# Two edge layers of a graph kernel: register tables read in fours, one-hots finished in fours, sorting products moved to the back half of a batch

## The chip, the cores and the metric

The kernel runs on one core of a Trainium2 chip. The metric is the device time of one execution in microseconds; lower is better. Three runs of the kernel before stand beside one profiled execution of it.

## What is computed

The reference is a small graph network on 50,000 nodes of 256 features, with two layers that each add their result to x. There are 50,000 edges; `src` and `dst` come in sorted by `dst`.

```python
def _L0_gnn_ref(x, edge_index, edge_type, weight, bias):
    row, col = (edge_index[0], edge_index[1])
    xt = jnp.einsum('ni,rio->rno', x, weight)
    messages = xt[edge_type, col]
    out = jax.ops.segment_sum(messages, row, num_segments=num_nodes)
    return jax.nn.relu(out + bias)
def _L1_gnn_ref(feat, W_self, W_neigh, src, dst):
    h_self = feat @ W_self
    h_neigh = feat @ W_neigh
    h_sparse = _maxk(h_neigh, MAXK)
    msg = h_sparse[src]
    summed = jax.ops.segment_sum(msg, dst, num_segments=n)
    deg = jax.ops.segment_sum(jnp.ones((src.shape[0],), dtype=feat.dtype), dst, num_segments=n)
    neigh = summed / jnp.maximum(deg, 1.0)[:, None]
    return h_self + neigh
h = jnp.maximum(_layernorm(x, axis=-1), 0.0)
x = x + _L0_gnn_ref(h, edge_index, edge_type_8, L0_gnn_weight, L0_gnn_bias)
h = jnp.maximum(_layernorm(x, axis=-1), 0.0)
x = x + _L1_gnn_ref(h, L1_gnn_W_self, L1_gnn_W_neigh, src, dst)
```

## The kernel before, in words

The program is written out by hand for five engines: TensorE (PE), VectorE (DVE), ScalarE (ACT), GpSimd (POOL) and SyncE (SP, which only issues transfers). Each has its own instruction stream, and they meet at counting semaphores. There are four stretches.

**Opening (to about 320 us).** Edges are grouped by relation, so that each tile of 128 edges has one weight matrix.

**First edge layer (about 320 to 1763 us).** It runs over 100 batches of four tiles of 128 edges. For each batch POOL gathers rows of x (L651), DVE takes their statistics (L883) and makes the masks that join edges with the same target (L910, L937), ACT takes the root (L1209) and normalises (L1203), PE folds (L1384), multiplies with the relation's weights and adds what the tile before it hands over (L1441, L1452), ACT evicts the message (L1221), and POOL adds it to the sums in memory (L663). PE's order within a batch is written out in `edge0_body`: for each of the four tiles j, a fold of batch b, a product of batch b-1, a degree count, and a quarter of some sorting work. ACT's order in `edge0_step` is: evict 0, turn, evict 1, evict 2, then root and normalise of the batch two further on, turn, evict 3. So the root of a batch stands in ACT's queue behind the eviction of tile 2, and DVE waits for that root at L892 before it goes on.

The sorting work prepares the second edge layer and is spread over the same batches by `PHASES`: 13 batches "hist" (8 of them count, L1403), 27 "rank" (25 chunks of 16 tiles, L1417, and two to drain), 56 "sort" (7 tiles each, L1429), and 5 "rest" with none. In a batch DVE makes the one-hots of a chunk last (`hist_hots`, `rank_hots`, `sort_hots`), after the batch's own work. PE waits for them at j = 0:

```python
def sort_place(c, p, j):
    if j == 0:
        pe.wait_ge(sort_hot, c + 1)
    for t in range(j * CC // B, (j + 1) * CC // B):
```

In the rank phase SP also loads two broadcast rows for each chunk (512 and 392 KB).

**Node stretch (about 1815 to 3115 us).** Both dense products of layer two and the top 32 of each row, over 98 batches. The change leaves it alone. Between it and the first layer stands a short stretch in which DVE works out small tables for the second edge layer (L1110 to L1126).

**Second edge layer (about 3138 to 3802 us).** The sorted edges (392 tiles of 128) are merged with 392 blocks of 128 nodes in 784 steps: each step adds one tile's rows into one block. For each step ACT makes a one-hot in two operations, an Abs (`near_step`, L1315) and a Relu (`hot_step`, L1321), PE multiplies it with a tile of gathered rows (L1539), and DVE scales the product and adds it to the block, which lies in SBUF (L1187). POOL gathers tiles into a ring of 16 (L722), SP loads and stores the blocks in groups of four (L582, L596). PE may be eight steps ahead of DVE (eight PSUM banks), ACT eight ahead of PE (`HOTS`).

Which ring slot and which block a step uses is not known when the program is built; PE and DVE read it from tables in SBUF into registers, once for a group of 16 steps: PE 20 words (L1527), DVE 32 words (L1172). SP and POOL read one word (L594) and four words (L745) for their own waits, and PE one word for each product of the first layer (L1434).

```python
def add_steps(i):
    _, words = nc.values_load_multi_w_load_instructions(
        place[0:1, bass.ds(i, 1), :].rearrange("o g w -> o (g w)"), engines=[mybir.EngineType.DVE],
        min_val=0, max_val=(YR - 1) * D, skip_runtime_bounds_check_because=KNOWN_WORDS)
    for k in range(GROUP):
        if k % HALF_GROUP == 0:
            last = nc.s_assert_within(words[GROUP + k + HALF_GROUP - 1], 0, TILES - 1)
            dve.wait_ge(y_ready, last // B + 1)
        dve.wait_ge(steps1, i * GROUP + (k + 1))
```

Of the kernel before, what the change touches and what calls it, by code (L numbers as in the profile page):

```python
# [51 lines left out]
QUARTERS = 4  # L52
HI = 98
# [90 lines left out]
def graph_layers(nc, x, src, dst, etype, w_rel, bias, w_self, w_neigh, out):  # L144
# [7 lines left out]
    with ctx:  # L152
# [145 lines left out]
        starts_pad = sb("starts_pad", [P, SLOTS - TILES, 2 * LO], F16)  # L298
# [13 lines left out]
        RC, RCHUNKS = 16, 25  # L312
# [34 lines left out]
        place = view(zone_b, 0, [STEPS1 // GROUP, 2 * GROUP], I32)  # L347
        fetch = view(zone_b, 2 * STEPS1, [STEPS1 // GROUP, GROUP + QUARTERS], I32)
# [5 lines left out]
        HOTS = 8  # L354
        near = view(zone_c, 0, [4, P])
        hot1 = view(zone_c, 4 * P, [HOTS, P])
        YR = 32
        YG = YR // B
        y = view(zone_c, 12 * P, [YR, D])
# [262 lines left out]
        def _(pool):  # L622
# [4 lines left out]
            nc.gpsimd.memset(starts_pad[:, :, :], 0.0)  # L627
# [133 lines left out]
        def _(dve):  # L761
# [348 lines left out]
            def grouped(row):  # L1110
                return row.rearrange("o (g s) -> o g s", s=GROUP)

            last_of_quarter = grouped(tile_of[0:1, :])[:, :, GROUP // QUARTERS - 1:GROUP:GROUP // QUARTERS]
            v.tensor_scalar(fetch[0:1, :, GROUP:], last_of_quarter, float(TILES - 1), float(RING), ALU.min, ALU.add)
            v.tensor_copy(place[0:1, :, GROUP:], grouped(node_of[0:1, :]))
            v.tensor_copy(path_i[0:1, 0, :], tile_of[0:1, :])
            link(v.tensor_scalar(path_i[0:1, 1, :], node_of[0:1, :], 0.0, None, ALU.add))
            link(v.tensor_scalar(path_i[0:1, 0, :], path_i[0:1, 0, :], RING - 1, None, ALU.bitwise_and))
            link(v.tensor_scalar(path_i[0:1, 1, :], path_i[0:1, 1, :], YR - 1, None, ALU.bitwise_and))
            v.tensor_scalar(fetch[0:1, :, 0:GROUP], grouped(path_i[0:1, 0, :]), float(D), None, ALU.mult)  # L1120
            link(v.tensor_scalar(place[0:1, :, 0:GROUP], grouped(path_i[0:1, 1, :]), float(D), None, ALU.mult))
# [49 lines left out]
            def add_steps(i):  # L1171
                _, words = nc.values_load_multi_w_load_instructions(  # L1172
                    place[0:1, bass.ds(i, 1), :].rearrange("o g w -> o (g w)"), engines=[mybir.EngineType.DVE],
                    min_val=0, max_val=(YR - 1) * D, skip_runtime_bounds_check_because=KNOWN_WORDS)
                nodes = [nc.s_assert_within(w, 0, TILES - 1, skip_runtime_bounds_check_because=KNOWN_WORDS)
                         for w in words[GROUP:]]
                for k in range(GROUP):
                    to, node = y_cols[:, bass.ds(words[k], D)], rdeg[:, bass.ds(nodes[k], 1)]
                    if k % HALF_GROUP == 0:
                        last = nc.s_assert_within(words[GROUP + k + HALF_GROUP - 1], 0, TILES - 1)  # L1180
                        dve.wait_ge(y_ready, last // B + 1)  # L1181
                    dve.wait_ge(steps1, i * GROUP + (k + 1))  # L1182
                    if k == 0:
                        wait_from(dve, summed, i * GROUP, i, 1)
                    else:
                        mine = dve.lower_val(i * GROUP + k)
                    ins = v.scalar_tensor_tensor(to, bank[k % 8][:, 0:D], node, to, ALU.mult, ALU.add)  # L1187
                    if k > 0:
                        ins._wait_ge(summed, mine)
                    ins.then_inc(summed, 1)  # L1190
# [7 lines left out]
        def _(act):  # L1198
# [113 lines left out]
            def near_step(s, k):  # L1312

                wait_from(act, hot1_done, s - 3, s, 4)
                nc.scalar.activation(near[:, k % 4, :], iota_f[:, 0:P], ACT.Abs, bias=minus_key[:, bass.ds(s, 1)]  # L1315
                                     ).then_inc(near1, 1)

            def hot_step(s, k):
                wait_from(act, steps1, s - HOTS + 1, s, HOTS)
                act.wait_ge(near1, s + 1)  # L1320
                nc.scalar.activation(hot1[:, k % HOTS, :], near[:, k % 4, :], ACT.Relu, bias=ones[:, 0:1], scale=-1.0  # L1321
                                     ).then_inc(hot1_done, 1)

            near_step(0, 0)
            for s in range(HOTS):
                near_step(s + 1, s + 1)
                hot_step(s, s)
            with act.Fori(1, STEPS1 // HOTS - 1) as i:
                for k in range(HOTS):
                    near_step(i * HOTS + (k + 1), k + 1)  # L1330
                    hot_step(i * HOTS + k, k)
            for s in range(STEPS1 - HOTS, STEPS1):
                if s + 1 < STEPS1:
                    near_step(s + 1, s + 1)
                hot_step(s, s)
# [3 lines left out]
        def _(pe):  # L1339
# [57 lines left out]

            def hist_count(c, p, j):
                if j == 0:
                    pe.wait_ge(hist_hot, c + 1)  # L1400
                    wait_from(pe, hist_out, c - 1, c, 2)
                for t in range(j * HC // B, (j + 1) * HC // B):
# [5 lines left out]
            def rank_choose(c, p, j):  # L1408
                if j == 0:
                    pe.wait_ge(rank_hot, c + 1)  # L1410
                    wait_from(pe, rank_own, 4 * (c - 1), c, 2)
                for t in range(j * RC // B, (j + 1) * RC // B):
                    if isinstance(c, int) and c * RC + t >= TILES:
# [8 lines left out]
            def sort_place(c, p, j):  # L1422
                if j == 0:
                    pe.wait_ge(sort_hot, c + 1)
# [141 lines left out]
```

## Time and profile before

| what | value |
|---|---|
| three runs | 3809.34, 3813.48, 3813.64 us; median 3813.48 |
| profiled execution, its own time | 3807.38 us |
| its span | 3805.7 us |
| busy shares of the span | PE 71%, DVE 84%, ACT 56%, POOL 58% |
| granted TensorE clock, mean | 0.882 |

A line of a group of instructions gives line, engine, operation, output and input, count, then the busy time with the mean of one, then the idle time of the engine just before them and what ended it. A line of the waits gives the total, the number of times and the longest. In a timeline a line is one instruction or a run of equal ones (x16), with its start, its length and, in brackets, the idle time ahead of it. The name that ends an idle time is inferred. Instructions that only handle registers, waits and branches are not counted as busy, so an engine that loads registers looks idle; they show up when one asks for their line, with shortest, median and longest duration in ns.

### The profile page before, as it was taken

The numbers are of one execution on the slowest core, as the hardware profiler recorded it, in microseconds if no ns is written. First come the engines' busy times: TensorE is split into PE (matmuls) and PEld (weight loads), VectorE is DVE, ScalarE is ACT, GpSimd is POOL, SyncE is SP. The second block draws the span as 40 slices with busy tenths as digits, with TensorE's granted clock in tenths as the row PEclk, the third lists the DMA queues.
The fourth block names the chain that finished last, engine by engine and source line by source line (L and its number), as shares of the span: only waits on it lengthen the run. The fifth ranks groups of instructions, "written<-read, shape, count | busy, mean of one in ns | idle before, by whom it ended". The sixth has DMA issues, their size and how long they took to land. (4 is left out here: it accounts for less than half of the span.)

```text
span 3805.7 us, 67738 instructions
## 1 busy us (share of the span) xinstructions
PE 2699.1 (71%) x10746; PEld 1708.8 (45%) x10747; DVE 3212.1 (84%) x13878; ACT 2123.4 (56%) x6198; POOL 2213.8 (58%) x1536
## 2 busy tenths in 40 slices
PE   2666767667888888886777777777777746776666
PEld 1224655555666666664333333333333324554444
DVE  8998788888888888885899999999999985555555
ACT  3993333323333333333777777677777746777776
POOL 0005876667777777775555555555555535555554
PEclk9997888888999999998988888888888878888888
DMA  9602566666555555554344444444444437777776
GB/s 348 236 0 60 90 136 151 147 145 116 102 101 101 101 101 100 101 101 88 140 157 161 158 156 154 154 159 159 162 156 158 154 123 223 234 235 241 226 234 193
DMA packets 307277, 576.89 MB, mean 152 GB/s; under 512 B 32005, under 2 KB 187944, under 8 KB 307214
## 3 DMA queue, kind: packets, MB, share of 16 engines
q1 hardware_dynamic: 211598, 419.86, 32.8%
q0 software_dynamic: 95616, 156.31, 20.8%
q8 instruction: 25, 0.41, 0.0%
q14 instruction: 38, 0.31, 0.0%
HBM read 317.16 MB, written 258.88 MB: 151 GB/s over the span
## 5 line engine op out<-in xcount | busy, mean ns | idle before, releaser
L1517 PE MATMUL banks<-w,hT 128*128 128x512 f32 x1568 | 834.0, 693 | 194.1 <-ACT hT L1304 194.1
L663 POOL DMA_INDIRECT agg<-msg,sidx x400 | 660.9, 1652 | 227.2 <-issue 118.4
L651 POOL DMA_INDIRECT rows_in<-in_x,gidx x400 | 432.6, 1081 | 435.2 <-DVE gidx L899 305.3
L1539 PE MATMUL banks<-w,zone_c 128*128 x1568 | 467.5, 458 | 232.4 <-issue 106.5
L1187 DVE SCALAR_TENSOR_TENSOR zone_c<-banks,rdeg,zone_c 128x256 f32 x784 | 379.4, 484 | 297.6 <-issue 119.2
L1153 DVE MATCH_REPLACE8 zone_c<-best,zone_c 128x256 f32<-128x256 f32 x1568 | 624.4, 411 | 0.0
L1517 PEld LDWEIGHTS banks<-w,hT 128*128 128x128 f32 x1568 | 339.1, 222 | 632.7 <-issue 520.8
L1148 DVE MAX8 best<-zone_c 128x8 f32<-128x256 f32 x1568 | 548.6, 413 | 4.2
L707 POOL TENSOR_TENSOR zone_c<-msg,zone_c 128x1024 f32<-128x1024 f32 x98 | 232.6, 2374 | 515.0 <-ACT zone_c L1292 515.0
L722 POOL DMA_INDIRECT w<-hs,gidx x392 | 371.2, 947 | 270.0 <-issue 117.4
L1539 PEld LDWEIGHTS banks<-w,zone_c 128*128 128x128 f32 x1568 | 332.1, 227 | 368.2 <-issue 316.2
L1441 PE MATMUL banks<-w,hT 128*128 x1600 | 480.4, 428 | 18.5 <-issue 17.1
L1221 ACT COPY msg<-banks 128x256 f32<-128x256 f32 x400 | 148.0, 370 | 558.0 <-PE banks L1452 477.5
L1384 PE MATMUL banks<-pick,h 128*128 128x128 f32 x1600 | 293.2, 311 | 180.3 <-ACT h L1203 108.8
L1203 ACT ACTIVATE h<-zone_c,shift,rstd 128x256 f32<-128x256 f32 x392 | 203.3, 589 | 332.8 <-DVE shift L1133 332.8
L1321 ACT ACTIVATE zone_c<-zone_c,ones 128x128 f32<-128x128 f32 x784 | 306.0, 390 | 145.7 <-PE banks L1539 74.1
L1384 PEld LDWEIGHTS banks<-pick,h 128*128 128x128 f32 x1600 | 249.7, 213 | 222.8 <-issue 208.4
L1315 ACT ACTIVATE zone_c<-iota_f,minus_key 128x128 f32<-128x128 f32 x784 | 303.5, 387 | 59.3 <-issue 30.1
L1441 PEld LDWEIGHTS banks<-w,hT 128*128 128x128 f32 x1600 | 305.7, 213 | 67.0 <-issue 33.5
L696 POOL TENSOR_SCALAR zone_c<-zone_c 128x1024 f32<-128x1024 f32 x98 | 271.3, 2769 | 60.9 <-DMA zone_c<-agg 59.9
L1452 PE MATMUL banks<-msg,cross 128*128 128x256 f32 x798 | 259.0, 409 | 0.0
L1429 PE MATMUL banks<-zone_c 128*128 128x392 f16 x784 | 170.9, 335 | 118.6 <-DVE zone_c L1041 118.6
(227 smaller groups left out, 4981.1 us busy)
## 6 DMA issues: line engine op xcount, KB each, us to landing
out_rows<-zone_c SPq DMA_DIRECT2D x196, 512.0 KB, 2.6
agg<-bias SPq DMA_DIRECT2D x2, 25344.0 KB, 102.9
zone_c<-agg SPq DMA_DIRECT2D x98, 512.0 KB, 4.9
hs<-zone_c SPq DMA_DIRECT2D x98, 512.0 KB, 3.0
zone_c<-out_rows SPq DMA_DIRECT2D x98, 512.0 KB
rows_in<-in_x SPq DMA_DIRECT2D x97, 512.0 KB, 4.1
keyrow<-key_rows SPq DMA_DIRECT2D x100, 320.0 KB
zone_c<-bucket_rows SPq DMA_DIRECT2D x25, 512.0 KB
```

Of the source, the lines that this page charges most:

```text
L651: pool.indirect_dma_start(out=rows_in[p][:, j, :], out_offset=None, in_=x[:, :], in_offset=bass.IndirectOffsetOnAxis(ap=gidx[p][:, j:j + 1 ...
L663: pool.indirect_dma_start(out=agg[:, :], out_offset=bass.IndirectOffsetOnAxis(ap=sidx[p][:, j:j + 1], axis=0), in_=msg[p][:, j * D:(j + 1) ...
L722: pool.indirect_dma_start(out=ring[:, k, :], out_offset=None, in_=hs[:, :], in_offset=bass.IndirectOffsetOnAxis(ap=gidx1[p][:, k:k + 1], a ...
L1148: last = v.max(best[:, j, :], (work if k else neigh[p])[:, j, :])
L1153: last = v.match_replace(work[:, j, :], best[:, j, :], (work if k else neigh[p])[:, j, :], NEG)
L1187: ins = v.scalar_tensor_tensor(to, bank[k % 8][:, 0:D], node, to, ALU.mult, ALU.add)
L1315: nc.scalar.activation(near[:, k % 4, :], iota_f[:, 0:P], ACT.Abs, bias=minus_key[:, bass.ds(s, 1)]).then_inc(near1, 1)
L1321: nc.scalar.activation(hot1[:, k % HOTS, :], near[:, k % 4, :], ACT.Relu, bias=ones[:, 0:1], scale=-1.0).then_inc(hot1_done, 1)
L1384: last = mm(bank[j // 2][:, k * P:(k + 1) * P], h[p][:, j, c * P:(c + 1) * P], pick[p][j][:, 0:P], start=True, stop=True)
L1441: last = mm(to, hT[p][:, j // 2, k * P:(k + 1) * P], w0[:, bass.ds(rel, 1), c, :].rearrange("k r d -> k (r d)"), start=(c == 0), stop=alon ...
L1517: last = mm(bank[4 + j][:, :], hT[p][:, c, j * P:(j + 1) * P], w1[:, c, :], start=(c == 0), stop=(c == KC - 1))
L1539: mm(bank[k % 8][:, 0:D], hot1[:, k % HOTS, :], ring_cols[:, bass.ds(words[k], D)], start=True, stop=True).then_inc(steps1, 1)
```

## The change

1. Second edge layer: both tables are laid out in rows of four steps. DVE loads nine words every four steps (four block offsets, four block numbers, and the ready count of the fourth block, worked out beforehand) in place of 32 every sixteen; PE loads five in place of 20. DVE checks that blocks have arrived every four steps and not every eight.
2. Second edge layer: ACT makes four Abs, then one Relu over all four (128x512). The one-hot buffers grow from 8 to 16 and those of the Abs from 4 to 8; PE waits for ACT once in four steps.
3. First edge layer: the hist, rank and sort products on PE stand in the second half of a batch (j = 2 and 3), where the wait for DVE's one-hots now is. The rank chunks have 14 tiles in place of 16, so there are 28 in place of 25, and three of the "rest" batches become rank batches. The padding tile `starts_pad` falls away.

```diff
+PLACED = 4
+FETCHED = GROUP // QUARTERS
...
-        RC, RCHUNKS = 16, 25
+        RC, RCHUNKS = 14, 28
...
+        place = view(zone_b, 0, [STEPS1 // PLACED, 2 * PLACED + 1], I32)
+        fetch = view(zone_b, STEPS1 // PLACED * (2 * PLACED + 1), [STEPS1 // FETCHED, FETCHED + 1], I32)
...
-        HOTS = 8
-        near = view(zone_c, 0, [4, P])
+        HOTS, QUAD = 16, 4
+        near = view(zone_c, 0, [2, QUAD, P])
...
+            link(v.tensor_scalar(place[0:1, :, 2 * PLACED:],
+                                 grouped(path_i[0:1, 1, :], PLACED)[:, :, PLACED - 1:PLACED], 2, None,
+                                 ALU.logical_shift_right))
...
+            link(v.tensor_scalar(place[0:1, :, 2 * PLACED:], place[0:1, :, 2 * PLACED:], 1.0, None, ALU.add))
...
             def add_steps(i):
-                _, words = nc.values_load_multi_w_load_instructions(
-                    place[0:1, bass.ds(i, 1), :].rearrange("o g w -> o (g w)"), engines=[mybir.EngineType.DVE],
...
                 for k in range(GROUP):
+                    if k % PLACED == 0:
+                        _, words = nc.values_load_multi_w_load_instructions(
+                            place[0:1, bass.ds(i * (GROUP // PLACED) + k // PLACED, 1), :].rearrange(
+                                "o g w -> o (g w)"), engines=[mybir.EngineType.DVE],
+                            min_val=0, max_val=(YR - 1) * D, skip_runtime_bounds_check_because=KNOWN_WORDS)
...
+                        dve.wait_ge(y_ready, nc.s_assert_within(words[2 * PLACED], 1, NB))
+                    to, node = y_cols[:, bass.ds(words[k % PLACED], D)], rdeg[:, bass.ds(nodes[k % PLACED], 1)]
                     dve.wait_ge(steps1, i * GROUP + (k + 1))
...
+            def near_quad(q, k):
+
+                wait_from(act, hot1_done, q - 1, q, 2)
+                for j in range(QUAD):
+                    last = nc.scalar.activation(near[:, k % 2, j, :], iota_f[:, 0:P], ACT.Abs,
+                                                bias=minus_key[:, bass.ds(q * QUAD + j, 1)])
+                last.then_inc(near1, 1)
+
+            def hot_quad(q, k):
+                wait_from(act, steps1, q * QUAD + (QUAD - HOTS), q, HOTS // QUAD)
+                act.wait_ge(near1, q + 1)
+                nc.scalar.activation(hot1[:, k * QUAD:(k + 1) * QUAD, :], near[:, k % 2, :, :], ACT.Relu,
+                                     bias=ones[:, 0:1], scale=-1.0).then_inc(hot1_done, 1)
...
+            def half(j, n):
+
+                return range((2 * j - B) * n // B, (2 * j - B + 2) * n // B)
...
             def sort_place(c, p, j):
-                if j == 0:
+                if j == B // 2:
                     pe.wait_ge(sort_hot, c + 1)
-                for t in range(j * CC // B, (j + 1) * CC // B):
+                for t in half(j, CC):
...
-                    if phase == "sort":
+                    if j >= B // 2 and phase == "sort":
                         sort_place(c, pc, j)
...
             def merge_steps(i):
...
                 for k in range(GROUP):
-                    if k % (GROUP // QUARTERS) == 0:
-                        pe.wait_ge(arrived, nc.s_assert_within(words[GROUP + k // QUARTERS], 1, TILES + RING))
-                    pe.wait_ge(hot1_done, i * GROUP + (k + 1))
+                    if k % FETCHED == 0:
+                        _, words = nc.values_load_multi_w_load_instructions(
+                            fetch[0:1, bass.ds(i * QUARTERS + k // FETCHED, 1), :].rearrange("o g w -> o (g w)"),
...
+                        pe.wait_ge(arrived, nc.s_assert_within(words[FETCHED], 1, TILES + RING))
+                    if k % QUAD == 0:
+                        pe.wait_ge(hot1_done, i * (GROUP // QUAD) + (k // QUAD + 1))
```

`hist_count` and `rank_choose` are changed in the same way as `sort_place`.

## Rows read from the trace of the kernel before

**Rows 1.** Busy time in stretches: us, PE, PEld, DVE, ACT, POOL, PEclk, DMA share, GB/s.

```profile
512.00:900.00 388.00, 259.31 (x1456) 211.79 (x1456) 332.21 (x2030) 118.56 (x272) 267.13 (x199) 0.82 0.68 146
900.00:1690.00 790.00, 648.93 (x3328) 486.26 (x3324) 693.73 (x3733) 273.15 (x637) 613.38 (x465) 0.95 0.55 101
...
3138.00:3802.00 664.00, 467.12 (x1568) 331.69 (x1567) 379.10 (x784) 484.52 (x1550) 370.90 (x410) 0.85 0.72 227
```

**Rows 2.** Groups of instructions in 3137 to 3802 us, the second edge layer.

```profile
L1539 PE MATMUL banks<-w,zone_c 128*128 x1568 | 467.5, 458 | 232.4 <-issue 106.5 <-DVE zone_c L1187 57.7 <-POOLq L730 43.1
L1187 DVE SCALAR_TENSOR_TENSOR zone_c<-banks,rdeg,zone_c 128x256 f32 x784 | 379.4, 484 | 297.6 <-issue 119.2 <-PE banks L1539 115.4 <-remote 29.8
```

**Rows 3.** Timeline of DVE in 3137 to 3802 us.

```profile
3139.05 0.48 DVE L1187 SCALAR_TENSOR_TENSOR zone_c<-banks,rdeg,zone_c 128x256 f32 x1 [13.71 <-PE banks L1539]
...
3155.24 7.24 DVE L1187 SCALAR_TENSOR_TENSOR zone_c<-banks,rdeg,zone_c 128x256 f32 x14 [2.51 <-PE banks L1539]
...
3339.31 0.48 DVE L1187 SCALAR_TENSOR_TENSOR zone_c<-banks,rdeg,zone_c 128x256 f32 x1 [0.37 <-issue]
...
3485.67 8.28 DVE L1187 SCALAR_TENSOR_TENSOR zone_c<-banks,rdeg,zone_c 128x256 f32 x16 [4.52 <-issue]
...
3794.00 8.28 DVE L1187 SCALAR_TENSOR_TENSOR zone_c<-banks,rdeg,zone_c 128x256 f32 x16 [3.54 <-PE banks L1539]
```

**Rows 4.** Register loads by line: 32, 20, 4 and 1 words; min/median/max ns.

```profile
L1172 DVEq TENSOR_LOAD <-zone_b x49: 685/3174/4018, 3128.1 to 3790.4; - x49
L1527 PEldq TENSOR_LOAD <-zone_b x49: 16/2360/2940, 3128.1 to 3787.3; - x49
L745 POOLq TENSOR_LOAD <-tile_last x24: 317/324/1149, 3154.1 to 3767.5; - x24
L1434 PEldq TENSOR_LOAD <-btype x400: 295/302/712, 336.9 to 1752.3; - x134
```

**Rows 5.** Who waited for whom, 900 to 1690 us, mostly the sort phase.

```profile
PE banks L1429 <- DVE zone_c L1041: 116.3, 55, 3.9
...
DVE rstd L892 <- ACT std L1209: 50.1, 58, 1.9
```

**Rows 6.** Timeline of DVE, 1080 to 1125 us: one line a batch (L903), and its wait at L892.

```profile
1080.44 0.26 DVE L903 COPY lowcol<-low 128x4 f32 x1
...
1087.71 0.18 DVE L892 RECIPROCAL rstd<-std 128x4 f32<-128x4 f32 x1 [1.93 <-ACT std L1209]
...
1094.98 0.26 DVE L903 COPY lowcol<-low 128x4 f32 x1
...
1100.78 0.18 DVE L892 RECIPROCAL rstd<-std 128x4 f32<-128x4 f32 x1 [0.37 <-ACT std L1209]
...
1108.17 0.27 DVE L903 COPY lowcol<-low 128x4 f32 x1
```

**Rows 7.** Timeline of all engines in the same sort batches: POOL and PE.

```profile
1088.94 1.59 POOL L663 DMA_INDIRECT agg<-msg,sidx  x1 [0.30 <-issue]
...
1090.83 1.03 POOL L651 DMA_INDIRECT rows_in<-in_x,gidx  x1 [0.30 <-issue]
...
1095.12 0.51 PE L1429 MATMUL banks<-zone_c 128*128 128x392 f16 x2 [1.98 <-DVE zone_c L1041]
```

**Rows 8.** DVE's waits in 270 to 460 us, the hist phase.

```profile
DVE rstd L892 <- ACT std L1209: 11.1, 8, 3.4
```

**Rows 9.** DVE's waits in 512 to 900 us, the rank phase.

```profile
DVE gidx L927 <- DMA rows_in<-in_x,gidx: 26.4, 21, 4.6
```

**Rows 10.** Timeline of DVE in a rank batch: two of sixteen rank operations.

```profile
614.14 0.35 DVE L1009 SCALAR_TENSOR_TENSOR zone_a<-zone_c,bucket_col,upto 128x128 f16<-128x128 f16 x1
...
614.42 0.35 DVE L1009 SCALAR_TENSOR_TENSOR zone_a<-zone_c,bucket_col,upto 128x128 f16<-128x128 f16 x1
```

**Rows 11.** Timeline of DVE, 1690 to 1763 us: batch starts in the rest phase.

```profile
1698.21 1.40 DVE L883 BATCH_NORM_STATS2 stats<-rows_in 128x6 f32<-128x256 f32 x4
...
1734.67 1.40 DVE L883 BATCH_NORM_STATS2 stats<-rows_in 128x6 f32<-128x256 f32 x4
```

More of the change, by code:

```diff
@@ L1310, in _ @@
             node_over(act)
[L1312 to L1322, printed above, removed]
@@ new lines, in hot_quad @@
+            def hot_quad(q, k):
[3 more added lines that the diff above has]
+                                     bias=ones[:, 0:1], scale=-1.0).then_inc(hot1_done, 1)
+            QUADS, TURN = STEPS1 // QUAD, HOTS // QUAD
+            near_quad(0, 0)
+            for q in range(TURN):
+                near_quad(q + 1, q + 1)
+                hot_quad(q, q)
@@ L1338, in _ @@
+            with act.Fori(1, QUADS // TURN - 1) as i:
+                for k in range(TURN):
+                    near_quad(i * TURN + (k + 1), k + 1)
+                    hot_quad(i * TURN + k, k)
+            for q in range(QUADS - TURN, QUADS):
+                if q + 1 < QUADS:
+                    near_quad(q + 1, q + 1 - (QUADS - TURN))
+                hot_quad(q, q - (QUADS - TURN))
         @block.tensor
@@ L1396, in edge0_degree @@
                     last.then_inc(degrees0, 1)
+            def half(j, n):
+                return range((2 * j - B) * n // B, (2 * j - B + 2) * n // B)
             def hist_count(c, p, j):
-                if j == 0:
+                if j == B // 2:
                     pe.wait_ge(hist_hot, c + 1)
                     wait_from(pe, hist_out, c - 1, c, 2)
-                for t in range(j * HC // B, (j + 1) * HC // B):
+                for t in half(j, HC):
                     last = mm(bank[SORT + p][0:HI, t * LO:(t + 1) * LO], high_hot[p][:, t, :], low_hot[p][:, t, :],
@@ L1408, in rank_choose @@
             def rank_choose(c, p, j):
-                if j == 0:
+                if j == B // 2:
                     pe.wait_ge(rank_hot, c + 1)
                     wait_from(pe, rank_own, 4 * (c - 1), c, 2)
-                for t in range(j * RC // B, (j + 1) * RC // B):
-                    if isinstance(c, int) and c * RC + t >= TILES:
-                        of = starts_pad[0:HI, c * RC + t - TILES, :]
-                    else:
-                        of = starts16[0:HI, bass.ds(c * RC + t, 1), :].rearrange("p t l -> p (t l)")
+                for t in half(j, RC):
+                    of = starts16[0:HI, bass.ds(c * RC + t, 1), :].rearrange("p t l -> p (t l)")
                     last = mm(bank[SORT + p][:, t * 2 * LO:(t + 1) * 2 * LO], high_of[p][0:HI, t * P:(t + 1) * P], of,
@@ L1472, in edge0_body @@
                     edge0_degree(b, p, j)
-                    if phase == "hist" and c < HCHUNKS:
+                    if j >= B // 2 and phase == "hist" and c < HCHUNKS:
                         hist_count(c, pc, j)
-                    if phase == "rank" and inside(c, RCHUNKS):
+                    if j >= B // 2 and phase == "rank" and inside(c, RCHUNKS):
                         rank_choose(c, pc, j)
-                    if phase == "sort":
+                    if j >= B // 2 and phase == "sort":
                         sort_place(c, pc, j)
```

61 lines of the change are left out of this document (18 added, 43 removed).

## The prediction

> **What bounds the kernel now.** I read the busy time by stretches first, to see which engine is full where; then the groups and DVE's timeline in the second edge layer; then the register loads by their lines; last the waits and timelines of the first edge layer. The change touches three stretches [rows 1]: rank (388 us, DVE busy 332), sort (790 us, DVE 694), and the second edge layer (664 us, DVE only 379, PE 467, ACT 485).
>
> In the last, no engine is full, so the question is who makes the others wait. DVE's adds come in runs of sixteen that take 8.28 us, 0.52 each, with no break inside, and ahead of a run stands an idle time of about 4 us [rows 3]. PE could not feed such runs if it were behind. The break stands where DVE reads its 32 words: that load takes 3.17 us in the median [rows 4]. There are 48 of these breaks, from the one at 3155.24 (2.51 us) to the one at 3794.00 (3.54 us); their mean is 3.89 us, their sum 187 us [rows 3]. Of DVE's idle 298 us [rows 2] that is by far the most: 13.7 us lie ahead of the first add [rows 3], 28 us are the regular gap of 0.036 between adds (0.52 less 0.484), and some 69 us are single stalls, among them 23 gaps of up to 0.37 us where PE at its lower clock level was late [rows 3]. Names on the idle time differ from break to break (issue, PE); the place does not. So **DVE alone sets the second edge layer**: 784 x 0.52 = 407, plus loads, plus some 70.
>
> In the sort phase DVE starts a batch after 14.5 us (1080.44 to 1094.98) or after 13.2 (1094.98 to 1108.17); the long one holds a wait of 1.93 us for ACT's root, the short one 0.37 [rows 6]. The root stands in ACT's queue behind the eviction of tile 2, that behind PE's product, and PE waits in tile 0 for the one-hots that DVE makes last: 116 us in 55 batches [rows 5]. It is a loop: DVE waits for ACT, ACT for PE, PE for DVE.
>
> **First edge layer.** *Sort.* Moved to tiles 2 and 3, PE's wait no longer stands ahead of the products of tiles 0 to 2, so the eviction of tile 2 is early in every batch and DVE's wait falls to what the round trip costs, 0.37 us: 50.1 - 58 x 0.37 = **-29 us** [rows 5, 6]. What is late next is POOL: a gather and an add cost 1.03 + 0.30 + 1.59 + 0.30 = 3.22 us, four of them 12.9 a batch [rows 7], just under DVE's 13.1; so there is no more to gain behind it. Queued behind the moved wait are the fold, product and sorting of tile 3; its message is evicted after ACT's normalisation as now, and POOL reaches it last.
> *Hist.* The same loop: 11.1 - 8 x 0.37 = 8 at most [rows 8]; I take **-6**.
> *Rank.* A chunk loses two of sixteen operations at 0.28 us (614.14 to 614.42) [rows 10], and about 0.1 us in the mask that shrinks with it: 0.65 us of a batch of 388/25 = 15.5 [rows 1]. But there are 28 such batches, and three rest batches that took 36.5 us (1698.21 to 1734.67) [rows 11] go. Now: 25 x 15.5 + 36.5 = 424. Afterwards 28 x 14.85 = 416 if DVE sets the pace, 28 x 15.5 = 434 if the gathers that DVE also waits for (26 us in 21 batches [rows 9]) do. SP loads 28 smaller pairs of rows in place of 25, the same bytes but for 8 tiles. I take 15.1: 423, **-1**.
> *Small.* Two tiny table operations on DVE between the layers and ACT's first quad, four Abs before the first Relu: **+2** together. The memset that goes is hidden in the opening.
>
> **Second edge layer.** Removed: 48 breaks of 3.89 us, of which 48 x (3.89 - 0.04) = 185 us are beyond the regular gap. Added: 195 breaks around a load of nine words. What such a load costs, the trace does not show. Four words cost 0.32 us (POOL), 20 words 2.36 (PE), 32 words 3.17 (DVE) [rows 4]. Nine 32nds of the last are 0.89, the line between the first two gives 0.96; nine is nearer to four than to 20, and I take 0.92. Around the load: now a break is 3.89 + 0.48 from add to add, less 3.17, so 1.2 us for loop branch, setting up and checks. In the middle of a run five such register instructions fit into one 0.52 us slot without a trace, so I take 0.5 for the three loads inside a group and 1.1 for the one that still crosses the loop. A load begins while the add ahead of it runs, so one slot of 0.52 is hidden each time. That is 147 x (0.92 + 0.5 - 0.52) + 48 x (0.92 + 1.1 - 0.52) = 132 + 72 = 204 against 185: **+19 us**. In general it is 195 x load + 25.
> Ends: at four words' price (0.32) 87, so -98. Above, if words come four at a time, nine words are three trips of 3.17/8 = 0.40, so 1.19: 257, +72. At the full price of 20 words (2.36) it would be 485, +300; that end I leave out of the range, since 12 more words cost only 0.8 and so words do count.
>
> **At nothing.** PE's loads of five words: PE is up to eight steps ahead, 4 us of DVE's work, and has 232 us idle [rows 2]; uncovered, 196 loads at 0.4 would be 78 us. ACT's quads: ACT is busy 485 of 664 [rows 1], up to twelve steps ahead afterwards, and does fewer instructions; a late quad would hold PE, then DVE, but the buffers are twice as deep. DVE's finer check on arrived blocks can only end earlier.
>
> The Trainium skill, "DMA: Bandwidth & Descriptors", section "Latency and other measured facts", states a floor of about 600 ns for a register load, and gives it as the reason to read four values at once. The rows disagree with the figure: one word took 0.30 us and four 0.32 [rows 4]. By that floor, with the slope that the rows have between 20 and 32 words (0.81 / 12 = 0.068 us a word), nine words would cost 0.6 + 9 x 0.068 = 1.21 us, and the layer 195 x 1.21 + 25 = 261 against 185, +76 in place of +19 (an estimate). So the rule, taken at its word, speaks against four loads in place of one; the trace does not bear out its floor.
>
> **Sum:** -29 - 6 - 1 + 2 + 19 = -15 us. On the profiled execution's own 3807.4 that gives 3792; the median of the runs is 6.1 us higher, so **3798 us** on the scale of the runs.
>
> **Rivals.**
> *B, slower: loads go by fours.* One and four words cost the same, 0.30 and 0.32 [rows 4], and 20 and 32 words are 0.47 and 0.40 for each four; so nine words may be three trips, 1.19 us. Then DVE loses 257 us and the layer +72, the whole 3798 + 53 = **3851**. It decides from a mean nine-word load of 1.01 us: there 195 x 1.01 + 25 = 222 = 185 + 37, and the first layer's gain is eaten. For it: the even prices for a four. Against it: the medians of the long loads hold waiting (their range is wide), which may not fall on short ones.
> *C: short loads slip between the transfers.* Long loads may be long because they run into bursts of transfers (the DMA share is 0.72 there [rows 1]). Halfway between four words' price and mine, at 0.62 us a load: 195 x 0.62 + 25 = 146, -39, so 3798 - 58 = **3740**.
> *D: the sort loop keeps its pace.* If POOL's 12.9 us with its own waits is what really sets the mean batch of 790/58 = 13.6 [rows 1], the 29 us stay: 3798 + 29 = **3827**. For it: POOL is busy 613 of 790 and its issue gaps fill most of the rest [rows 1, 7]. Against it: the batches without the ACT wait take 13.1 to 13.2.
> That the change does nothing on ACT is in the forecast already: quads shorten an engine that nobody waits for.
>
> **Numbers.** The forecast has 0.47, with a range of its own of 3775 to 3815 (loads of 0.8 to 1.01); B 0.30, C 0.13, D 0.10. A measurement of this kernel can tell about 0.2%, 7.6 us, from no change, so faster means under 3806, slower over 3821. Faster: C and four fifths of the forecast, 0.51. The same: the rest of the forecast and the near edge of B and D, 0.15. Slower: 0.34. The range takes in the forecast, D, most of B and the near half of C: 3745 to 3852.
>
> **What would show it.** The line of DVE's loads should read 196 times, near 0.9 us, and DVE's runs four adds long with breaks near 1.0; over 1.0 in the load's mean, B is right. The wait at L892 in the sort phase should fall to 0.37 in every batch and batches to 13.1; if batches stay at 13.6 with POOL unbroken, D is. PE's wait for the sorting one-hots should nearly go. I am wrong in kind if after the change DVE's adds wait for PE or ACT inside a run.

## The result, and the profile after

The changed kernel is **slower**: 3973.01 us in the median of eight runs (3971.95 to 3977.22) against 3812.65 for the kernel before on the same chip, a ratio of 1.0432 with a 95% interval of 1.0418 to 1.0445. The forecast was 3798, at most 3852. The profiled execution took 3966.52 us, 159.1 more than that of before (3807.38).

Two points in DVE's timelines split the difference: the start of the last batch of the first edge layer, and the first and last add of the second. The fence is DVE's timeline after (start, length, operation, idle time ahead in brackets).

```profile
320.92 1.40 DVE L883 BATCH_NORM_STATS2 stats<-rows_in 128x6 f32<-128x256 f32 x4
...
1698.21 1.40 DVE L883 BATCH_NORM_STATS2 stats<-rows_in 128x6 f32<-128x256 f32 x4
...
3099.83 0.48 DVE L1189 SCALAR_TENSOR_TENSOR zone_c<-banks,rdeg,zone_c 128x256 f32 x1 [13.57 <-PE banks L1546]
...
3422.22 2.04 DVE L1189 SCALAR_TENSOR_TENSOR zone_c<-banks,rdeg,zone_c 128x256 f32 x4 [2.27 <-issue]
3427.68 2.04 DVE L1189 SCALAR_TENSOR_TENSOR zone_c<-banks,rdeg,zone_c 128x256 f32 x4 [3.41 <-issue]
3432.00 2.04 DVE L1189 SCALAR_TENSOR_TENSOR zone_c<-banks,rdeg,zone_c 128x256 f32 x4 [2.28 <-PE banks L1546]
3435.36 2.04 DVE L1189 SCALAR_TENSOR_TENSOR zone_c<-banks,rdeg,zone_c 128x256 f32 x4 [1.32 <-SPq L588]
```

The last batch of the first layer began at 1734.67 before [rows 11] and begins at 1698.21 now; the first add came at 3139.05 [rows 3] and comes at 3099.83, so 39.2 us were gained up to there. From the first add to the last (3960.9, next fence) the second edge layer takes 861.1 us in place of 662.7 (3139.05 to 3801.8): 198.4 lost. 198.4 - 39.2 = 159.2, which is the whole difference.

Inside the layer DVE's runs are four adds long, as the tables are read, with nothing between the four. The breaks are what is new: about 2.3, 3.4, 2.3 and 1.3 us, in this order, in every group of sixteen, with the short one ahead of step 0. They were forecast near 1.0. The next lines say what fills them: first the groups of PE's products and of the adds in the layer.

```profile
L1546 PE MATMUL banks<-w,zone_c 128*128 x1568 | 546.7, 510 | 344.3 <-DVE zone_c L1189 251.6 <-ACT zone_c L1325 54.5 <-POOLq L730 19.8
L1189 DVE SCALAR_TENSOR_TENSOR zone_c<-banks,rdeg,zone_c 128x256 f32 x784 | 379.4, 484 | 495.8 <-issue 244.9 <-PE banks L1546 206.1 <-SPq L588 23.8
```

Then the register loads, DVE's small register instructions and the adds by their lines (shortest, median, longest in ns; first and last start).

```profile
L1178 DVEq TENSOR_LOAD <-zone_b x196: 846/2068/3618, 3089.0 to 3956.7; - x196
...
L1535 PEldq TENSOR_LOAD <-zone_b x196: 617/1238/2575, 3089.0 to 3947.8; - x196
...
L1189 DVEq FUSED_REGOPS  x784: 80/80/99, 3099.7 to 3960.5; - x196
L1189 DVE SCALAR_TENSOR_TENSOR zone_c<-banks,rdeg,zone_c x784: 483/484/486, 3099.8 to 3960.9; 128x256 f32 x196
```

DVE's idle time went from 297.6 [rows 2] to 495.8 us at the same busy time. A load of nine words takes 2.07 us in the median, 2.09 in the mean, against 0.92 forecast: two thirds of what 32 words took in the median [rows 4]. PE waits 251.6 us for DVE, so DVE still sets the layer. One more thing is to be seen, and will matter: the small register instructions ahead of the adds take 80 ns, 99 at most. In the kernel before the same line was

```profile
L1187 DVEq FUSED_REGOPS  x784: 6/80/719, 3138.9 to 3801.4; - x196
```

so that some took 0.72 us. Call a register instruction slow that takes 0.6 to 0.85 us. Slow ones stand close together, in stretches: often on one engine alone, often on DVE, PE, ACT or SP at the same time, seldom on POOL, and not every register instruction in a stretch is slow. Counted over the five engines in the second layer (loads, waits and the issuing of transfers left out), the kernel before has 296 slow register instructions, the changed one 5. They don't follow TensorE's clock: in the kernel before 27% of them begin while the granted clock is at its lower level (1.2 GHz), where 29% of the layer lies.

In the first edge layer the sort phase went as forecast. This is DVE's wait for the root from 900 to 1690 us, then one line a batch in the sort phase, with the same wait:

```profile
DVE rstd L892 <- ACT std L1211: 21.5, 59, 0.4
```

```profile
1090.05 0.26 DVE L903 COPY lowcol<-low 128x4 f32 x1
...
1095.85 0.18 DVE L892 RECIPROCAL rstd<-std 128x4 f32<-128x4 f32 x1 [0.36 <-ACT std L1211]
...
1103.25 0.27 DVE L903 COPY lowcol<-low 128x4 f32 x1
...
1109.05 0.18 DVE L892 RECIPROCAL rstd<-std 128x4 f32<-128x4 f32 x1 [0.36 <-ACT std L1211]
...
1116.33 0.27 DVE L903 COPY lowcol<-low 128x4 f32 x1
```

The wait is 0.36 in every batch (50.1 us before [rows 5], 21.5 now), and batches take 13.20 and 13.08 where 14.5 and 13.2 alternated [rows 6]. PE's wait for the sorting one-hots fell from 116.3 us [rows 5] to 1.1.

The batch starts at the ends of the phases tell them apart: batches 13 and 40 of the kernel before, where rank and sort begin there, then batches 13 and 43 of the changed one.

```profile
517.21 1.40 DVE L883 BATCH_NORM_STATS2 stats<-rows_in 128x6 f32<-128x256 f32 x4
...
931.27 1.40 DVE L883 BATCH_NORM_STATS2 stats<-rows_in 128x6 f32<-128x256 f32 x4
```

```profile
517.41 1.40 DVE L883 BATCH_NORM_STATS2 stats<-rows_in 128x6 f32<-128x256 f32 x4
...
959.36 1.40 DVE L883 BATCH_NORM_STATS2 stats<-rows_in 128x6 f32<-128x256 f32 x4
```

With the first batch (320.53 before, 320.92 after) and the last (1734.67 and 1698.21), hist took 196.7 us before and 196.5 after, rank with the rest batches 414.1 + 36.5 = 450.5 and 442.0, and sort 766.9 and 738.9.

### The profile page after: what moved, and what is told of

It is laid out like the page before. It is cut to its first block, busy times and chain, and to the rows that moved or that the text cites. A ratio compares the mean times of both kernels' runs of the same rounds, so it can differ in the third digit from the quotient of the medians.

```text
span 3964.8 us, 66223 instructions
## 1 busy us (share of the span) xinstructions
PE 2757.8 (70%) x10738; PEld 1730.0 (44%) x10739; DVE 3210.1 (81%) x13885; ACT 2029.4 (51%) x5610; POOL 2218.8 (56%) x1535
## 4 chain that ended last, share of the span: by engine, by line
DVE 37%; issue 22%; PE 20%; DVEq 12%; DMA 5%; POOL 2%; ACT 1%; POOLq 0%; SPq 0%; ACTq 0%
DVE zone_c L1157 11%; DVEq L1178 9%; PE banks L1447 6%; DVE best L1152 6%; DVE zone_c L1189 6%; DMA agg<-msg,sidx 5%; PE banks L1389 4%; PE banks L1546 3%; PE banks L1458 3%; DVE zone_c L1164 3%; PE banks L1435 2%; DVE zone_c L848 2%; DVE zone_c L850 2%; DVE zone_c L853 1%; PE banks L1397 1%
## 5 line engine op out<-in xcount | busy, mean ns | idle before, releaser
L1546 PE MATMUL banks<-w,zone_c 128*128 x1568 | 546.7, 510 | 344.3 <-DVE zone_c L1189 251.6
L1189 DVE SCALAR_TENSOR_TENSOR zone_c<-banks,rdeg,zone_c 128x256 f32 x784 | 379.4, 484 | 495.8 <-issue 244.9
L651 POOL DMA_INDIRECT rows_in<-in_x,gidx x400 | 432.2, 1080 | 435.7 <-DVE gidx L899 305.3
L1546 PEld LDWEIGHTS banks<-w,zone_c 128*128 128x128 f32 x1568 | 350.4, 246 | 541.0 <-issue 491.9
L1325 ACT ACTIVATE zone_c<-zone_c,ones 128x512 f32<-128x512 f32 x196 | 141.1, 720 | 431.6 <-PE banks L1546 391.8
L1318 ACT ACTIVATE zone_c<-iota_f,minus_key 128x128 f32<-128x128 f32 x784 | 250.2, 389 | 53.1 <-DMA hs<-zone_c 25.8
L701 POOL TENSOR_TENSOR zone_c<-rows_in,zone_c 128x1024 f32<-128x1024 f32 x98 | 233.4, 2381 | 25.0 <-ACT h L1205 16.7
```

Of the source, the lines that this page charges most:

```text
L651: pool.indirect_dma_start(out=rows_in[p][:, j, :], out_offset=None, in_=x[:, :], in_offset=bass.IndirectOffsetOnAxis(ap=gidx[p][:, j:j + 1 ...
L1546: mm(bank[k % 8][:, 0:D], hot1[:, k % HOTS, :], ring_cols[:, bass.ds(words[k % FETCHED], D)], start=True, stop=True).then_inc(steps1, 1)
```

## The experiments

e1 to e4, e5 to e8, e9 to e12 and e13 to e15 ran in four groups, each group beside runs of the kernel before on the same chip. Ratios are against those runs, with 95% intervals.

### Is it the row's start, the place in the loop, or a collision?

The four loads of a group cost 0.85, 2.07, 3.21 and 2.07 us in the median (steps 0, 4, 8, 12); those at steps 4 and 12 are all within 0.1 us, the one at step 0 goes from 0.85 to 1.7. Nine words are 36 bytes, so a row begins 0, 1, 2 or 3 words behind a multiple of four words, in the same order.

**e1** moves DVE's table by one word (PE's by four, which leaves its rows as they were).

```diff
-place = view(zone_b, 0, [STEPS1 // PLACED, 2 * PLACED + 1], I32)
+place = view(zone_b, 1, [STEPS1 // PLACED, 2 * PLACED + 1], I32)
```

> The changed kernel, its table of nine-word rows moved up by one word in its zone; nothing else differs. In the changed kernel DVE's loads before steps 0, 4, 8, 12 of a group take 1.00, 2.07, 3.23, 2.07 us in the mean; the rows there begin 0, 1, 2, 3 words behind a multiple of four words. Theory A (start address): a load is short only where its row begins at a multiple of four words, and goes word by word elsewhere. Then the pattern turns by one: 2.07 at step 0, about 3.2 at step 4, 2.07 at step 8, 0.85 to 1.0 at step 12; the time stays within 15 us of 3973. Theory B (place in the loop): the load behind the loop's branch is short and the ones issued right behind an add are long, whatever the address: 1.00, 2.07, 3.23, 2.07 as before, time within 8 us of 3973. Theory C (collision with transfers and other engines' loads): no fixed pattern follows the address; as B here.

DVE's timeline in e1, one group, steps 4, 8, 12 and 0:

```profile
3446.74 2.04 DVE L1189 SCALAR_TENSOR_TENSOR zone_c<-banks,rdeg,zone_c 128x256 f32 x4 [2.27 <-PE banks L1546]
3452.18 2.04 DVE L1189 SCALAR_TENSOR_TENSOR zone_c<-banks,rdeg,zone_c 128x256 f32 x4 [3.40 <-issue]
3455.27 2.05 DVE L1189 SCALAR_TENSOR_TENSOR zone_c<-banks,rdeg,zone_c 128x256 f32 x4 [1.04 <-issue]
3460.93 2.04 DVE L1189 SCALAR_TENSOR_TENSOR zone_c<-banks,rdeg,zone_c 128x256 f32 x4 [3.62 <-issue]
```

The short break moved from step 0 to step 12, with the row that now begins at a multiple of four words: the loads' medians are 3.17 (step 0), 2.06, 3.19 and 0.85. That is theory A, and neither B nor C. What A had wrong is the 1.1 us on top: it did not turn with the address. It stays at step 8, and the load at step 0, behind the loop's branch, has it as well once it is long. So the time rose to 1.0512 (1.0491 to 1.0533), where A expected no change. What these 1.1 us are stays open; with aligned rows (e2, next) the load at step 8 takes 0.84 us and has them no longer.

**e2** pads the rows of both tables and loads the same words.

```diff
-place = view(zone_b, 0, [STEPS1 // PLACED, 2 * PLACED + 1], I32)
+place = view(zone_b, 0, [STEPS1 // PLACED, 12], I32)[:, :, 0:2 * PLACED + 1]
-fetch = view(zone_b, ..., [STEPS1 // FETCHED, FETCHED + 1], I32)
+fetch = view(zone_b, ..., [STEPS1 // FETCHED, 8], I32)[:, :, 0:FETCHED + 1]
```

> The changed kernel with its table rows padded, DVE's to twelve words of which nine are loaded, PE's to eight of which five are loaded, so that each row begins at a multiple of four words. Theory A (start address): all of DVE's loads take 0.85 to 1.0 us; 147 loads fall by 1.22 us at least, 179 us, so 3794 us or less, down to 3746 if the further 1.1 us of the load before step 8 goes as well. PE's loads of 1.24 us fall to 0.62. Theories B (place in the loop) and C (collision): loads of 1.00, 2.07, 3.23, 2.07 us as in the changed kernel, time within 8 us of 3973.

It ran at 0.9961 (0.9948 to 0.9974), 159 us under the changed kernel by the two medians (3814.16 and 3973.01, on two chips), 180 by the two ratios. The loads of DVE and of PE by their lines, then the adds' group:

```profile
L1178 DVEq TENSOR_LOAD <-zone_b x196: 17/842/2184, 3095.8 to 3808.4; - x196
...
L1535 PEldq TENSOR_LOAD <-zone_b x196: 17/588/2100, 3095.8 to 3802.9; - x196
```

```profile
L1189 DVE SCALAR_TENSOR_TENSOR zone_c<-banks,rdeg,zone_c 128x256 f32 x784 | 379.3, 484 | 339.5 <-PE banks L1546 157.8 <-issue 111.9 <-remote 30.3
```

Nine aligned words take 0.84 us, five 0.59. A row's start is shown as the cause: of 198 us of idle time that the change added for DVE (495.8 - 297.6), padding takes 156 away (495.8 - 339.5), which is also what the layer lost (861.1 to 704.7). It is not all: with aligned rows the layer still takes 704.7 us against 662.7. And the slow register instructions are back, 208 of them.

**e5** tests the price on another length: the tables of before (32 words once in sixteen steps), DVE's moved by one word.

```diff
-place = view(zone_b, 0, [STEPS1 // GROUP, 2 * GROUP], I32)
+place = view(zone_b, 1, [STEPS1 // GROUP, 2 * GROUP], I32)
```

> The kernel of e4 (first layer's part, ACT's quads, tables once in sixteen steps), with DVE's table of 32-word rows moved up by one word, so that no row begins at a multiple of four words. Theory A, price by the word: nine words cost 0.84 us aligned and 2.07 us not, 0.23 us a word; then 32 words cost 7.4 us in place of 2.1 to 3.2, and the layer grows by 48 x 4.2 to 5.1: 200 to 245 us slower than e4's ratio of 0.984, so about 1.037 to 1.049 of the kernel before. Theory A2, a fixed penalty for a row that begins between: 1.2 us a load as for nine words, 59 us slower than e4, 1.000 of the kernel before.

1.0379 (1.0352 to 1.0406), and the load

```profile
L1172 DVEq TENSOR_LOAD <-zone_b x49: 7155/8342/9171, 3096.1 to 3933.6; - x49
```

takes 8.34 us: 0.26 a word, near 2.07 / 9 = 0.23. Aligned, the same load took 2.39 us in the median in e4, the kernel that e5 is made from. So it is a price by the word and not a fixed penalty. The kernel has 33 slow register instructions (e4: 304).

### The parts by themselves

**e3** is the first layer's part alone, **e8** its halves alone (chunks of 16 tiles in 25 batches stay), **e9** ACT's quads alone, **e4** and its repeat **e12** first layer and quads with the tables of before.

```diff
e3, e8 (hist_count, rank_choose, sort_place alike)
-                if j == 0:
+                if j == B // 2:
-                for t in range(j * CC // B, (j + 1) * CC // B):
+                for t in half(j, CC):
e3
-        RC, RCHUNKS = 16, 25
+        RC, RCHUNKS = 14, 28
e9 (near_quad and hot_quad as in the change)
-        HOTS = 8
+        HOTS, QUAD = 16, 4
-                    pe.wait_ge(hot1_done, i * GROUP + (k + 1))
+                    if k % QUAD == 0:
+                        pe.wait_ge(hot1_done, i * (GROUP // QUAD) + (k // QUAD + 1))
e4, e12: the edits of e3 and e9 together
```

> The kernel before with the first layer's part of the change alone (products in the second half of a batch, chunks of 14 tiles). If the 38 us that the changed kernel's first layer is shorter in the trace come from this part and the second layer doesn't give them back: 3775 us, 3769 to 3781. If the shorter first layer only moves work or waits into what follows: 3800 or more.

> The kernel before with the hist, rank and sort products in the second half of a batch and nothing else (rank chunks stay at 16 tiles in 25 batches, second layer as before). e3 with both parts of the first layer's change ran at 0.9896 of the kernel before (36 us in its trace). If the moved wait is worth the 29 us of the sort phase and the chunks of 14 the rest: 0.992 to 0.993. If the chunks do nothing: 0.9896 again.

e3 ran at 0.9896 (0.9879 to 0.9912), 36 us under the kernel before, and e8 at 0.9906 (0.9886 to 0.9925). The first layer keeps its gain, and the halves alone give it; the chunks of 14 add nothing that the intervals can tell.

> The changed kernel with the tables of before (32 words for DVE and 20 for PE once in sixteen steps), so the first layer's part and ACT's quads alone. In the changed kernel the 60 single stalls inside DVE's runs (64 us in the kernel before) are gone. Theory D: they went because of ACT's quads, which issue fewer instructions and wait less often: 3775 - 64 = 3711 us. Theory E: they went because DVE became slower and so everything else was early; ACT's quads by themselves do nothing: 3767 to 3783 us, as the first layer's part alone.

> The kernel before with ACT's quads alone (four Abs, one Relu, buffers of 16 and 8, PE waits once in four steps); tables and first layer as before. The prediction costed this at nothing, since DVE waits for PE only 7 us in the second layer and nobody for ACT: 0.998 to 1.002 of the kernel before. Rival: e4 stood 20 us under e3, which differs by the quads alone, so they gain 20 us: 0.994 to 0.996.

> The kernel of e4 once more, beside the quads alone: first layer's part, quads, tables once in sixteen steps. If e4's ratio holds on another chip: 0.982 to 0.987 of the kernel before, 56 us less. If part of it was that chip: 0.988 to 0.991, what the first layer's part alone gave.

e4 ran at 0.9844 (0.9822 to 0.9865), 20 us under e3 on the same chip; e9 at 0.9942 (0.9929 to 0.9956), 25 us by its medians; e12 at 0.9838 (0.9819 to 0.9857). So the quads, costed at nothing, gain 20 to 25 us. Theory D was right that they gain and put it too high. In e9 DVE's idle time reads

```profile
L1187 DVE SCALAR_TENSOR_TENSOR zone_c<-banks,rdeg,zone_c 128x256 f32 x784 | 379.3, 484 | 271.1 <-issue 118.0 <-PE banks L1543 110.9 <-remote 10.7
```

26.5 us less than [rows 2], and the slow register instructions are 186 in place of 296. That ACT issues fewer instructions fits; how the one brings the other isn't shown. **The version of e4 and e12 beats both kernels**: by 57 and 64 us the kernel before beside it, and by over 200 the changed one, which ran on another chip.

### Shorter loads

> The kernel of e4, but DVE loads only the 16 block numbers of a group and works out the offset in its ring from each in registers (number modulo 32, times 256). Theory F: the load's length is what the break costs, so 16 words at four a trip take about 1.07 us in place of 2.1 to 2.4, and 48 breaks fall by 1.0 to 1.3 us: 50 to 60 us under e4, 0.969 to 0.971 of the kernel before. Theory G: the break is filled by something else (the loop's branch, waiting), and a shorter load ends in the same place: e4's 0.984. A third way: the additional register work does not fit beside an add of 0.52 us, the runs of adds get slower, and the time is over e4's.

> The kernel of e4, but DVE loads four block numbers every four steps and works out the offsets in registers; rows of four words, so each begins at a multiple of four words. In e2 a break inside a group was longer than the load by 0.18 us beyond the regular gap, and by 0.6 where it crosses the loop. With 0.32 us for four words (the price POOL pays): 147 x 0.50 + 48 x 0.92 = 118 us in breaks in place of 207, so 89 us under e4, 0.961 of the kernel before. Rival: when DVE is faster, PE, the gathers or the stretches in which all engines' register instructions take 0.72 us eat the gain: no better than e6.

```diff
e6
-        place = view(zone_b, 0, [STEPS1 // GROUP, 2 * GROUP], I32)
+        place = view(zone_b, 0, [STEPS1 // GROUP, GROUP], I32)
-                    to, node = y_cols[:, bass.ds(words[k], D)], rdeg[:, bass.ds(nodes[k], 1)]
+                    to, node = y_cols[:, bass.ds(nodes[k] % YR * D, D)], rdeg[:, bass.ds(nodes[k], 1)]
e7 (loaded at k % PLACED == 0)
+        place = view(zone_b, 0, [STEPS1 // PLACED, PLACED], I32)
```

Both missed. e6 ran at 0.9907 (0.9882 to 0.9933). Its load is 1.24 us in the median and the breaks fell from 207 us in e4 to 115, but the stalls inside the runs rose from 45 to 137, and the layer stood at 658.8 us (e4: 660.6).

```profile
L1169 DVEq TENSOR_LOAD <-zone_b x49: 358/1244/2590, 3096.2 to 3755.3; - x49
```

By its ratio e6 lies over e4, the third way that was named for it: more register work inside the runs. Of its 137 us of stalls 110 have a slow register instruction of DVE in them, so this work costs where it meets the stretches. e7 ran at 1.0125 (1.0078 to 1.0171), its layer at 712.3 in the profiled run, the fastest of four (3823 to 3874 us). Its loads and small register instructions by their lines, and the adds' group:

```profile
L1171 DVEq TENSOR_LOAD <-zone_b x196: 4/344/1002, 3094.3 to 3815.0; - x196
...
L1184 DVEq FUSED_REGOPS  x784: 3/125/728, 3105.0 to 3817.2; - x196
```

```profile
L1184 DVE SCALAR_TENSOR_TENSOR zone_c<-banks,rdeg,zone_c 128x256 f32 x784 | 379.4, 484 | 347.2 <-PE banks L1541 160.0 <-issue 104.5 <-DVE zone_c L1184 36.7
```

A load of 0.34 us, and still slower than one of 2 to 3 us once in sixteen steps: the load is no longer what fills the time. Of e7's 80 us of stalls inside runs 72 have a slow register instruction of DVE in them, and so have 111 of its 225 us of breaks. What starts the stretches was the last question.

### What starts the slow stretches

```diff
e10 (on e4), e11 (on e7), loads and stores alike
-                sp.dma_start(y[:, g * B:(g + 1) * B, :], out[bass.ds(k * BE, BE), :].rearrange("(j p) d -> p j d", p=P)
+                sp.dma_start(y[0:32, g * B:(g + 1) * B, :], out[bass.ds(k * BE, BE), :].rearrange("(j p) d -> p j d", p=P)[0:32]
e13 (on e4), e14 (on e7), loads and stores alike
+                    sp.sem_inc(y_in[g], 16)
e15 (on e7), in gather1; the relays go on
+                if first:
                     pool.indirect_dma_start(
```

> The kernel of e4, but SP loads and stores only 32 of the 128 rows of each tile of a block in the second layer (the other rows are left out); every transfer is still issued. In e4 the second layer takes 661 us with 304 register instructions of 0.6 to 0.85 us, where such an instruction takes 0.02 to 0.2 us otherwise; in the changed kernel, which moves its bytes over 861 us, there are 5. Theory H (bytes): the slow instructions come with the transfers' load, so they nearly go, and the layer takes 784 x 0.52 + 48 x 4 = 600 us or less, 60 us under e4. Theory I (instruction count, or the issuing of transfers): the slow instructions stay, the layer takes 650 to 670 us.

> The kernel of e7 (four block numbers every four steps) with the same three quarters of the block transfers left out. e7's layer took 712 us, 225 in breaks and 81 in stalls inside runs. Theory H (bytes): stalls go, the breaks inside a group take 1.0 us beyond the regular gap (50.4 us for 49 of them in e7), so 407 + 147 x 1.03 + 48 x 1.04 = 608 us or less. Theory I: 700 us or more.

> The kernel of e4 with SP's block transfers of the second layer not issued at all (but for the first eight loads and the last eight stores); SP raises the same semaphores itself. e10 showed that the bytes of these transfers don't matter. Theory J: issuing them starts the stretches of slow register instructions (in e4 and its repeat about 75 of them, one in 8.2 us, for 98 groups of blocks). Then they go, and the layer falls from 640 to 660 us to what the adds and clean breaks need, 784 x 0.52 + 48 x 2.6 = 532 us: 0.95 of the kernel before. Theory K: the stretches come from DVE, PE and ACT alone (their register instructions collide); then they stay and the layer stays over 620 us.

> The kernel of e7 (four block numbers every four steps) with the block transfers left out in the same way. If the stretches go with the issuing (J), the layer takes the adds and clean breaks: 407 + 147 x 0.48 + 48 x 1.0 = 526 us, no longer slower than the table read once in sixteen steps (e13), so that short loads lose only by the stretches. If they don't (K): about 700 us, as e7.

> The kernel of e7 with POOL's gathers of the second layer left out after the first sixteen tiles (PE multiplies what lies in the ring); SP's block transfers as in e7. If SP's transfers start the slow stretches (J): about as e7, 680 to 712 us for the layer. If POOL's gathers do: 526 to 560 us.

With a quarter of the bytes the layer took 663.1 us (e10, 0.9881, 0.9863 to 0.9899) and 783.6 (e11, 1.0239, 1.0221 to 1.0258), with 436 and 327 slow register instructions (e4 304, e7 224): theory H falls. Without the block transfers it took 650.1 (e13, 0.9869, 0.9826 to 0.9911) and 794.8 (e14, 1.0275, 1.023 to 1.0319), with 350 and 293: theory J falls, and with fewer transfers the kernel with short loads was even slower than e7 (1.0125); why isn't shown. Without the gathers (e15, 0.9627, 0.955 to 0.9704) it took 552.4, in the range named for the gathers. Its lines, the adds' group and DVE's timeline:

```profile
L1172 DVEq TENSOR_LOAD <-zone_b x196: 340/344/610, 3102.5 to 3663.4; - x196
...
L1185 DVEq FUSED_REGOPS  x784: 123/125/177, 3113.2 to 3665.5; - x196
```

```profile
L1185 DVE SCALAR_TENSOR_TENSOR zone_c<-banks,rdeg,zone_c 128x256 f32 x784 | 379.3, 484 | 187.3 <-PE banks L1542 115.9 <-DVE zone_c L1185 37.9 <-SPq L588 9.1
```

```profile
3424.55 2.04 DVE L1185 SCALAR_TENSOR_TENSOR zone_c<-banks,rdeg,zone_c 128x256 f32 x4 [0.65 <-PE banks L1542]
3427.24 2.04 DVE L1185 SCALAR_TENSOR_TENSOR zone_c<-banks,rdeg,zone_c 128x256 f32 x4 [0.65 <-PE banks L1542]
3429.93 2.04 DVE L1185 SCALAR_TENSOR_TENSOR zone_c<-banks,rdeg,zone_c 128x256 f32 x4 [0.65 <-DVE zone_c L1185]
3432.93 2.04 DVE L1185 SCALAR_TENSOR_TENSOR zone_c<-banks,rdeg,zone_c 128x256 f32 x4 [0.96 <-SPq L588]
```

Nothing takes 0.72 us any more (6 slow instructions), every break is the load with its checks (0.65 us, 0.96 where the loop's branch is in it), and the layer is 160 us shorter than e7's. So in this kernel POOL's gathers are needed for the stretches. They aren't enough: the changed kernel makes the same 392 gathers and has 5 slow instructions, e5 33. Both have long layers (861.1 and 842.9 us), in which the gathers come less densely; but e14 has 293 in 794.8 us. Whether it is the gathers' issuing, their reads, or how densely they come was not tried.

## Why the prediction was wrong

- **What bounds the layer** was right: DVE's adds come in unbroken runs, breaks stand where it reads its table, and PE waits for DVE.
- **First edge layer**, -36 forecast: -36.9 us at the last batch (1734.67 - 320.53 before, 1698.21 - 320.92 after), 36 in e3. *Sort* was right in mechanism and size: -29 forecast, the wait fell by 28.6 and the phase by 28.1. That the sum fits so well is luck, since two other misses cancel. *Hist* (-6) did not come, the phase lost 0.2 us: the wait for the root fell from 11.1 [rows 8] to 3.6, but DVE then waited longer for its gathered rows at L927 (10.5 us before, 19.6 now, in the same stretch). *Rank* with the rest batches (-1) lost 8.6; the forecast took 15.1 us a batch, and the 30 batches of the phase, two of them to drain, take 14.7. How much of this the chunks of 14 bring is below what the ratios of e3 and e8 can tell. Rival D falls.
- **A load of nine words**, 0.92 us: this is the step that failed. The place was right, the size was not. It measured 2.09, which is 195 x (2.09 - 0.92) = +229 us. The forecast interpolated between 4, 20 and 32 words. All of those are read from rows that begin at a multiple of four words (4, 20 and 32 are such multiples themselves); nine and five are not, and three of four such rows are read a word at a time. The row that could have warned is that of one word: 0.30 us, as much as four [rows 4]. The upper end of the bounds, 2.36 us and +300, was worked out and then **left out of the range** with an argument on the slope between two aligned lengths. That end's load was the nearest to the truth.
- **Around a load**, 25 us: the breaks took 453.3 us beyond the regular gap, 408.1 of them loads (195 x 2.093), so 45.
- **Single stalls and PE's lateness**, some 70 us, were taken to stay: they went, -70. With DVE this slow PE is far ahead of it; as soon as the loads are short, stalls are back (37 us in e2, 80 in e7). About 20 of the 70 may be the quads' doing, since in e9, with the tables of before, 51 are left.
- Together: 19 + 229 + 20 - 70 = 198, as measured.
- **At nothing**: PE's loads cost 1.48 us in the mean, not 0.4, and were hidden, as said: after the first group each product that DVE waits for at a break had ended at least 5.8 us before the add. ACT's quads are worth 20 to 25 us with the tables of before (e9, e4). What they bring beside tables in fours was not tried.
- **Rival B** had the right side, and its price by fours holds for aligned rows (0.84 us, three trips of 0.28); its 1.19 and +72 came from a load of 3.17 us, where e13 has 2.10 in the median for the same 32 words. What happened is a rival that the prediction didn't have. Rival C falls: the loads didn't slip between transfers.
- The Trainium skill, "Runtime: NRT & Kernel Launch", section "Instruction fetch mechanics", states about 200 ns a register, even in bulk, for the register loads that the runtime adds to a program. The page has those read from HBM; the tables here lie in SBUF, so no run here shows the figure for the case it is stated for. Rows that begin between two multiples come near it (0.23 and 0.26 us a word), aligned ones don't (0.84 / 9 = 0.09). Taken over all the same, it would give nine words 1.8 us, and the layer 195 x 1.8 + 25 - 185 = +191 (an estimate).

**With the rows aligned** the idea still doesn't pay: e2 stands at 0.9961 where e4, the same kernel with the tables of before, stands at 0.9844 on the same chip, 44 us apart. Its breaks take 260 us beyond the regular gap, where e4's take 207: four of 1.03 us or more, 1.37 in the mean, stand in place of one of 4.35.

## What to carry to other kernels

When a table is read into registers, let each row begin at a multiple of sixteen bytes, and check what a changed row length does to the start of every row, not of the first alone. When a price is bounded from both sides by rows, ask in what the rows are all alike (here: all aligned), and keep the far end in the range if the new operation is not. A sum that fits is no proof of its terms: compare them one by one. A stall in a trace need not belong to the instruction in which it is seen: before paying for its removal, leave out a suspected neighbour and see whether it goes.

## What the runs showed of the hardware

- A register load from a row that begins at a multiple of four words took, in the median, 0.34 us for four words (e7), 0.59 for five and 0.84 for nine (e2), and 1.24 for 16 (e6). For 32 words the medians go from 1.05 us (e10) to 3.29 (e12); 2.10 is that of e13, where 23 of 49 loads lie within 0.02 us of it. From other starts five words took 1.24, nine 2.07 (the changed kernel), 32 words 8.34 (e5).
- Stretches in which many register instructions of DVE, PE, ACT and SP take about 0.72 us each, where the medians shown here are 0.08 and 0.13, were seen in the second edge layer (outside it no kernel has more than one such instruction). They stayed with a quarter of the bytes of SP's block transfers and without these transfers, and were gone without POOL's gathers (e15), which made the layer 160 us shorter than e7's. The layer stayed at 636 to 663 us in every kernel with 16-step tables, aligned rows and gathers, but for e3 (678); that the stretches hold it there is argued from the stalls of e6 and e7, not shown.
